# Column sums of a ternary weight: fifteen block additions on GpSimd and one matrix product, in place of sixteen products

**Trace summary.** The page is one execution under the profiler, slowest core; times in us unless marked ns, Lnnn a source line. Parts: engine busy times, 40 slices in busy tenths (PEclk is TensorE's granted clock), DMA queues, the critical chain, the costliest instruction groups (busy, mean ns, idle before and its releaser), DMA issues.

```text
span 1108.2 us, 16984 instructions
## 1 busy us (share of the span) xinstructions
PE 1085.2 (98%) x5700; PEld 518.4 (47%) x5700; DVE 658.4 (59%) x1527; ACT 709.3 (64%) x1580; POOL 86.7 (8%) x127
## 2 busy tenths in 40 slices
PE   3999999999999999999999999999999999999998
PEld 1444454545454555454544544454444444444443
DVE  7956676465555655756667556647656555554534
ACT  6766767686676644775666754745848466474764
POOL 0001101010002111000000021100000000000000
PEclk9999999999999999999999999999999999999999
DMA  9565753645455365364445554743747465463744
GB/s 340 115 114 124 176 101 77 124 91 101 92 108 122 87 132 109 67 121 92 95 84 94 100 121 88 170 105 79 133 90 139 94 130 109 96 133 67 134 95 96
DMA packets 381511, 125.93 MB, mean 114 GB/s; under 512 B 370416, under 2 KB 370416, under 8 KB 380912
## 3 DMA queue, kind: packets, MB, share of 16 engines
q1 hardware_dynamic: 375360, 109.10, 49.9%
q0 software_dynamic: 4512, 15.73, 4.8%
q10 hardware_dynamic: 1552, 0.01, 0.1%
HBM read 25.17 MB, written 8.39 MB: 30 GB/s over the span
## 4 chain that ended last, share of the span: by engine, by line
PE 95%; ACT 2%; DMA 1%; issue 1%; DVE 0%; SPq 0%; POOL 0%; ACTq 0%; DVEq 0%
PE A L416 39%; PE H L400 39%; PE S L455 7%; PE S L432 5%; PE SQ L531 2%; ACT qT L730 1%; PE SQ L543 1%; PE SQ L416 1%; PE S L439 1%; PE SQ L539 0%; DMA X<-x 0%; ACT scratch L645 0%; PE S L604 0%; ACT scratch L659 0%; PE S L587 0%
## 5 line engine op out<-in xcount | busy, mean ns | idle before, releaser
L400 PE MATMUL H<-wf,xT 128*128 128x512 fp8e4 x2048 | 486.5, 380 | 2.8 <-DVE wf L1132 1.6
L416 PE MATMUL A<-wp,scratch 128*128 128x512 fp8e4 x2016 | 475.6, 379 | 0.0
L856 DVE SCALAR_TENSOR_TENSOR scratch<-scratch,kap 128x512 f16<-128x512 f32 x256 | 191.9, 751 | 329.3 <-ACT scratch L667 328.5
L659 ACT ACTIVATE scratch<-H,hscale 128x512 f32<-128x512 f32 x256 | 175.1, 684 | 324.7 <-PE H L400 324.0
L400 PEld LDWEIGHTS H<-wf,xT 128*128 128x128 f16 x2048 | 198.7, 98 | 240.7 <-DVE wf L1132 3.5
L416 PEld LDWEIGHTS A<-wp,scratch 128*128 128x128 f16 x2016 | 197.3, 98 | 237.8
L667 ACT ACTIVATE scratch<-scratch,kap 128x512 f16<-128x512 f32 x256 | 183.3, 716 | 4.5
L674 ACT ACTIVATE dump<-scratch 128x512 f32<-128x512 f32 x256 | 157.4, 615 | 0.0
L849 DVE TENSOR_TENSOR scratch<-scratch 128x512 f16<-128x512 f32 x128 | 87.2, 684 | 1.6 <-ACT scratch L651 1.6
L455 PE MATMUL S<-U,qT 128*128 128x512 f16 x384 | 88.1, 379 | 0.0
L645 ACT ACTIVATE scratch<-X,nbF,rf 128x512 f32<-128x512 f32 x64 | 51.5, 805 | 50.1 <-DVE nbF L843 30.7
(11 more groups left out here) (171 smaller groups left out, 562.0 us busy)
## 6 DMA issues: line engine op xcount, KB each, us to landing
out<-X SPq DMA_DIRECT2D x32, 256.0 KB, 2.5
X<-x POOLq DMA_DIRECT2D x14, 512.0 KB, 4.4
X<-wfT SPq DMA_DIRECT2D x4, 1024.0 KB, 10.7
scratch<-scratch SPq DMA_TRANSPOSE x256, 3.1
scratch<-WT POOLq DMA_DIRECT2D x12, 256.0 KB, 2.9
Gacc<-WT POOLq DMA_DIRECT2D x12, 256.0 KB, 3.1
X<-wpT SPq DMA_DIRECT2D x2, 1024.0 KB, 16.5
scratch<-wpT SPq DMA_DIRECT2D x2, 1024.0 KB, 16.2
```

The costliest lines, as they stand in the source:

```text
L400: last = nc.tensor.matmul(H[s % 2][:], xT[:, n % 2, DC * h + c, i * P:(i + 1) * P], wf[:, c, j * D:(j + 1) * D], start=(c == 0 and h == 0) ...
L416: last = nc.tensor.matmul(A_of(u)[:], GT[:, Q % T_RING, 4 * h + f, :], wp[:, 4 * j + f, :], start=(j == 0 and f == 0 and h == 0), stop=(j ...
L659: nc.scalar.activation(gf[:, Q % G_RING, :], H[s % 2][:], ACT.Gelu, scale=hscale[:, 0:1], accum_out=g_sum[:, n % 2, i, j:j + 1]).then_inc( ...
L856: V.scalar_tensor_tensor(g[:, D:2 * D], gf[:, Q % G_RING, :], kap[:, 0:1], g[:, 0:D], ALU.mult, ALU.subtract).then_inc(lo_done, 1)
```

**Starting point.**

- time, median of 3 runs: 1109.86 us (1109.23 to 1109.90)
- the profiled execution: 1110.0 us, its span 1108.2 us
- TensorE matmul busy: 1085.2 us, 98% of the span, 5700 instructions
- VectorE busy: 658.4 us, 59%
- ScalarE busy: 709.3 us, 64%
- GpSimd busy: 86.7 us, 8%, 127 instructions
- chain that ended last: 95% TensorE, 2% ScalarE, 1% DMA, 1% issue
- granted TensorE clock: 1.0 of full speed

**Reference program.**

```python
def ternarize_weights(w):
    gamma = jnp.mean(jnp.abs(w))
    return jnp.sign(jnp.round(w / (gamma + EPS))) * gamma

def bitlinear(x, w):
    xn = layer_norm(x)
    x_hat = xn + jax.lax.stop_gradient(absmax_quant(xn) - xn)
    w_hat = w + jax.lax.stop_gradient(ternarize_weights(w) - w)
    return jnp.einsum('bsd,od->bso', x_hat, w_hat)

# feed-forward block
h = bitlinear(x, w_fc)                  # 512 -> 2048
h = jax.nn.gelu(h, approximate=False)
return bitlinear(h, w_proj)             # 2048 -> 512

# whole
x = x + 0.5 * _L0_ffn_ref(_layernorm(x, axis=-1), ...)
x = x + _L0_attn_ref(_layernorm(x, axis=-1), ...)
x = x + 0.5 * _L0_ffn_ref(_layernorm(x, axis=-1), ...)
```

**Modification.** Tsum's space is used, until Tsum is written, as a 16-bit tile wp_sum of 128 x 512. GpSimd adds the 16 blocks of wp into it, three or four additions after each piece of wp is ready; each addition waits for the one before. The load of x that stood after the second `rsqrt` stands ahead of it, and so do the additions of the first three pieces; those of the fourth stand behind it. At step 15 TensorE waits for the fifteen additions and makes one product with the ones, of wp_sum, in place of sixteen.

```diff
+        wp_sum = Tsum[:].bitcast(F16)[:, 0:D]
...
+        wp_added = sem("wp_added")
...
             load_x(2)
             load_x(3)
+
+            def add_wp(q):
+                pool.wait_ge(tern_p, q + 1)
+                for c in range(4 * q, 4 * q + 4):
+                    if c > 1:
+                        pool.wait_ge(wp_added, c - 1)
+                    if c > 0:
+                        nc.gpsimd.tensor_tensor(wp_sum, wp[:, 0, :] if c == 1 else wp_sum, wp[:, c, :], ALU.add
+                                                ).then_inc(wp_added, 1)
+
+            add_wp(0)
+            add_wp(1)
+            load_x(4)
+            add_wp(2)
             rsqrt(pw, ve, ln_pre["F"], ln_pow["F"], 1)
-            pool.wait_ge(tern_p, 2)
-            load_x(4)
+            add_wp(3)
...
                 if b == 15:
-                    pe.wait_ge(tern_p, 4)
-                    for c in range(FB):
-                        last = nc.tensor.matmul(S[1][:], ones16[:], wp[:, c, :], start=(c == 0),
-                                                stop=(c == FB - 1))
-                    last.then_inc(tsum_ready, 1)
+                    pe.wait_ge(wp_added, FB - 1)
+                    nc.tensor.matmul(S[1][:], ones16[:], wp_sum, start=True, stop=True).then_inc(tsum_ready, 1)
```

**Forecast.** TensorE was taken to bound the kernel: 3.24 us saved, less about 0.5 for a new wait at tile 1 and about 0.5 for late additions, gives 2.3 us, so 1107.6 us, range 1106.4 to 1110.2.

**Outcome.** The kernel needs nearly the same time, 0.44% more.

The changed kernel takes 1114.62 us, the median of 6 runs (1113.94 to 1115.31), against 1109.73 us for the kernel before (6 runs, 1109.23 to 1109.90): slower by 4.9 us, ratio 1.0044, 95% interval 1.0031 to 1.0057. The profiled execution took 1114.17 us, its span is 1112.4 us.

A forecast was written before the change was run, and what follows sets the result against it.

The forecast's parts named there:

- TensorE bounds the kernel here: Around the column sums TensorE's rows stand back to back, and it is 98% busy over the span.
- 3.24 us of products come off the path: At the column sums, sixteen products take 3.45 us; one is left, so 3.24 us come off if nothing new waits.
- ScalarE's chain can move up by 2.26 us: ScalarE idles only 2.26 us before its GELU at 79.13; with 0.5 us slack at tile 1, TensorE keeps at most 2.8.
- the last four additions start at 67.5 us: GpSimd's last four start when its power ends, at 67.5 us; TensorE wants their result at 73.75, 6.2 us later.
- late additions cost about 0.5 us: Before TensorE's one product, additions a little late where VectorE's own work holds them up take back about 0.5 us.
- an addition takes 1.5 us, and 2.1 at most: On GpSimd, 1.5 us each, an estimate; 2.1 us is an upper bound, four times 0.52 us for 128 columns.
- The strongest way to the other side: Additions of 2.5 us push the power back 2 us; TensorE waits 5.8 us; 1112.4 us; chance of slower 0.16.

**Why the prediction was wrong.**

The forecast was 1107.6 us, a gain of 2.3 on the 1109.86 us known then; the kernel lost 4.9. The main cause: the fifteen additions on GpSimd hold VectorE up. While an addition is under way, VectorE's instructions beside it stretch (1.41 us to 2.25 for two remainders, 1.28 to 2.12 for the comparison with the threshold, 2.35 to 3.06 for the ternary piece), 2.4 us for each of the first three groups of additions. VectorE has only 0.9 us of idle time there. The first addition of the fourth group then holds up the instruction before the bias of tile 1's normalisation, from 0.16 to 0.98 us.

By this sum (three times 2.4, less 0.9, and 0.8 more) the bias comes 7.1 us later; 7.0 were measured. ScalarE waits for the bias, and everything at tile 0's end hangs on it. The slack that the forecast had found there, 2.26 us before ScalarE's GELU and 0.5 us behind the VectorE instructions that finish tile 0's rows (the row products), takes up 2.8 us. TensorE's first product of tile 1 with wp came 4.3 us later than before. Another 0.4 us was lost near 495 us, where TensorE waits for a GELU 0.79 us in place of 0.36.

The runs show it by size. The delay of the bias is read from each trace, counted from VectorE's reduction for the second weight's threshold near 33 us. The runs with fewer than fifteen additions leave blocks out of the column sums; only their time is meant.

| what is run | bias later by | time against before |
|---|---|---|
| one product, no additions | 0.0 us | -1.8 us |
| one product, the last four additions alone | 0.8 us | -0.8 us (interval holds 0) |
| one product, the first seven additions | 3.8 us | +1.9 us |
| one product, the first eleven additions | 6.2 us | +4.5 us |
| one product, all fifteen (the change) | 7.0 us | +4.9 us |
| sixteen products, all fifteen, sum unread | 7.0 us | +5.5 us |
| sixteen products, fifteen fills in place of additions | 0.7 us | -0.1 us (interval holds 0) |

With one product the time follows the delay of the bias almost one for one, because the product time that was saved has already used up the slack. The fills, which read nothing, leave VectorE's two-input instructions as they were, and the time with them: GpSimd's being busy is not the cause.

Point by point:

- That TensorE bounds the kernel here, and 3.24 us of products come off the path: right as to the work, but the path kept less. With one product and no additions the kernel gained 1.8 us. The trace of that run gives 2.7 us at the end of tile 0 and 0.8 us less than that further on, where near 490 us TensorE waits for a GELU 1.18 us in place of 0.36. The forecast looked at the next 20 us only.
- That ScalarE's chain can move up by 2.26 us, and with 0.5 us of slack TensorE keeps at most 2.8: right; 2.7 us was kept at tile 1's first product.
- That the last four additions start at 67.5 us, when the power ends, and that late additions cost about 0.5 us: this is the step that failed. It took the trace of the kernel before for VectorE's course and asked only what VectorE does to GpSimd's additions. What the additions do to VectorE stood in the sum at nothing. The runs put it at 6.7 us, from 1107.97 with one product and no additions to 1114.62 with all fifteen. The power ended at 73.2 us, because the variance that it needs came late.
- That an addition takes 1.5 us, and 2.1 at most: 1.5 was too long for the last four (4.94 us, 1.24 each), where VectorE is often idle, and too short for the groups beside a full VectorE (8.18 us for four, 2.04 each, the longest 3.03). With the last four alone they ended 1.3 us before TensorE's turn.
- The strongest way to the other side, additions of 2.5 us, a wait of 5.8 us on TensorE and 1112.4 us: the time did go that way and a wait of 4.13 us came, but the reasoning doesn't hold. It had the power wait for GpSimd, while GpSimd waited 1.19 us for VectorE. The wait isn't the cause of the loss either. With the additions kept and the sixteen products back, so that TensorE never waited for GpSimd, the time was 1115.3 us, no better. With the last four additions left out it was 1114.2.
- Not foreseen: TensorE's clock. After 4.13 us of idling it was granted 0.5 of full speed for about three microseconds, and sixteen products took 5.34 us in place of 3.46. In the changed kernel this 1.9 us is nearly hidden: TensorE still came 0.5 us too early for the row products of tile 0 at 98.23 us. The two ways, TensorE's wait and slow clock on one side, the late bias through ScalarE and VectorE on the other, end within 0.5 us of each other, and both begin with the late VectorE.

Left open: how much the slow clock adds to the 5.5 us of the run with the sixteen products, where it came behind a wait for turned rows. The rows of that run give about 1.0 us as an estimate, but no run was made with the same idle time and the full clock.

**What to carry to other kernels.**

Before work is moved to an idle engine, ask what it shares with the engines that are busy at that time, and price both: here the additions nearly fitted into GpSimd's idle time and cost VectorE 2.4 us for each group. An engine that is 59% busy over the span may have no slack in the one stage where the work lands, so its slack is read from that stage. And a wait that is new in the trace need not be the loss: take it away and see whether the time falls.

**What the runs showed of the hardware.**

- A GpSimd addition of two 128 x 512 16-bit tiles takes 1.09 us at its shortest, 2.04 on average beside a full VectorE, and 3.03 at its longest. VectorE's instructions beside it stretch too, so the two engines hold each other up.
- A VectorE instruction with two inputs of only 128 x 4 values, 0.16 us by itself, took 0.99 us when it started 0.12 us after an addition, and ended 0.02 us after it: even the smallest such instruction can cost the length of an addition.
- VectorE's one-input statistics were not stretched by the additions (1.27 us for two, 1.28 before). Beside fills the operations with two inputs kept their time, and the comparison with the threshold took 1.86 us in place of 1.28.
- TensorE's granted clock fell to 0.5 after single waits of 4.13 and 2.76 us, and after two of 0.36 and 2.26 us with eight products between them. It stayed at 1.0 after 0.38 and 1.62 us with eight products between.
